# Who reads the projected keys out of PSUM: VectorE in place of ScalarE, in the node units without a fused group

### What does this kernel compute?

```python
def _mha(q, k, v, wq, wk, wv, wo):
    qh = (q @ wq).reshape(B, S, H, dh)
    kh = (k @ wk).reshape(B, S, H, dh)
    vh = (v @ wv).reshape(B, S, H, dh)
    scores = jnp.einsum('bqhd,bkhd->bhqk', qh, kh) / jnp.sqrt(dh)
    attn = jax.nn.softmax(scores, axis=-1)
    return jnp.einsum('bhqk,bkhd->bqhd', attn, vh).reshape(B, S, d) @ wo

for c in range(NUM_NOD):                          # six nodes, D = 1024, H = 8
    q = ew[c, 0] * (nodes[in_q] @ We[eq] + be[eq])
    k = ew[c, 1] * (nodes[in_k] @ We[ek] + be[ek])
    v = ew[c, 2] * (nodes[in_v] @ We[ev] + be[ev])
    o = _mha(q, k, v, Wq[c], Wk[c], Wv[c], Wo[c])
    nodes[c] = act_w[c] * o + q
...
x = x + s * g      # s: the first attention layer, g: silu of the nodes' output
```

### What does the change do?

In node units without a fused group the projected keys are read out of `pF` by VectorE in `k_out` (a `tensor_scalar` multiply or add), no longer by ScalarE (an `activation`). These evictions count on a semaphore of their own, `k_evict_by_vector`, and who waits for keys picks the right one. In the first attention layer (`"l"`) and in units with a fused group all stays as it was. VectorE's eviction stands in its program where the squares of the keys stood, just ahead of them.

```diff
+    def k_by_vector(u):
+
+        return fused(u) is None
...
+    kvv = tally("k_evict_by_vector")
...
-                for t in (kmm, kev, ksq, knm, knx):
+                for t in (kmm, kvv if k_by_vector(u) else kev, ksq, knm, knx):
...
+    def wait_k(eng, u):
+
+        if u in kvv.at:
+            eng.wait_ge(kvv.sem, kvv[u])
+        else:
+            eng.wait_ge(kev.sem, kev[u])
...
                     if qt == 0 and (tag, h, 3) in k_unit:
-                        t.wait_ge(kev.sem, kev[k_unit[(tag, h, 3)]])
+                        for b in range(4):
+                            if (tag, h, b) in k_unit:
+                                wait_k(t, k_unit[(tag, h, b)])
...
                 k0, u0 = users[i - 1]
-                e0 = {"q": qev, "k": kev, "F": fev, "b": bev}[k0]
+                if k0 == "k":
+                    wait_k(t, u0)
+                    return
+                e0 = {"q": qev, "F": fev, "b": bev}[k0]
                 t.wait_ge(e0.sem, e0[u0])
...
-                if tag != "l" and "k" in groups(u) and p == groups(u)["k"][-1][0] + 1:
+                if tag != "l" and "k" in groups(u) and not k_by_vector(u) and p == groups(u)["k"][-1][0] + 1:
                     s.wait_ge(kmm.sem, kmm[u])
...
                     if kt == 0:
                         kev.tell(s.activation(dst, pF, AF.Copy, scale=root(0)), u)
                     else:
-                        if kt != tag and (kh_, kb) == (0, 0):
-                            s.wait_ge(bev.sem, bev[(tag, *divmod(FIRST_FUSED + 16, 4))])
                         kev.tell(s.activation(dst, pF, AF.Identity, bias=k_bias(kt, kh_)), u)
...
-            v.wait_ge(kev.sem, kev[u])
+            elif k_by_vector(u):
+                kt = k_beside[u][0]
+                v.wait_ge(kmm.sem, kmm[u])
+                if kt != u[0] and (h, b) == (0, 0):
+                    v.wait_ge(bev.sem, bev[(u[0], *divmod(FIRST_FUSED + 16, 4))])
+                if kt == 0:
+                    kvv.tell(v.tensor_scalar(dst, pF, root(0), None, ALU.mult), u)
+                else:
+                    kvv.tell(v.tensor_scalar(dst, pF, k_bias(kt, h), None, ALU.add), u)
+            wait_k(v, u)
             ksq.tell(v.tensor_tensor(sqb[:, QW:2 * QW], dst, dst, ALU.mult), u)
```

### Where does the old version spend its time?

The page is one execution under the profiler, slowest core; times in us unless marked ns, Lnnn a source line. Parts: engine busy times, 40 slices in busy tenths (PEclk is TensorE's granted clock), DMA queues, the critical chain, the costliest instruction groups (busy, mean ns, idle before and its releaser), DMA issues.

```text
span 4119.7 us, 69128 instructions; the slowest of 8 cores (4115.1 to 4119.7 us)
## 1 busy us (share of the span) xinstructions
PE 3900.5 (95%) x20317; PEld 1718.1 (42%) x20317; DVE 2254.7 (55%) x4640; ACT 2610.7 (63%) x2961; POOL 125.1 (3%) x177
## 2 busy tenths in 40 slices
PE   6888899999999999999999999999999999999996
PEld 3222234444444444444444444444444443444433
DVE  4567641666623666425666236665246664256666
ACT  3678843888805889216889008886128893149995
POOL 1000000000000000000000000000000000000001
PEclk9999999999999999999999999999999999999998
DMA  7300115213144012354031353031250041400416
GB/s 149 42 1 1 22 44 87 32 16 52 32 81 61 18 24 38 85 85 66 16 56 27 103 67 48 17 51 27 62 82 15 19 89 33 87 11 6 81 33 103
DMA packets 188759, 202.73 MB, mean 49 GB/s; under 512 B 131718, under 2 KB 131894, under 8 KB 187704
## 3 DMA queue, kind: packets, MB, share of 16 engines
q0 software_dynamic: 47824, 99.63, 16.9%
q1 hardware_dynamic: 140352, 98.59, 10.4%
q10 hardware_dynamic: 232, 0.10, 0.0%
HBM read 234.98 MB, written 62.91 MB: 72 GB/s over the span
## 4 chain that ended last, share of the span: by engine, by line
PE 77%; issue 10%; ACT 8%; DVE 3%; DMA 1%; ACTq 0%; DVEq 0%; POOL 0%; POOLq 0%
PE pt L623 15%; PE pt L826 13%; PE pt L597 11%; PE pt L844 11%; PE pt L525 9%; PE pt L533 6%; ACT att L1093 5%; PE pt L932 3%; PE pt L630 3%; PE pt L695 1%; ACT lnt L1049 1%; PE pt L718 1%; ACT slots L1093 1%; DMA wu<-aWv 1%; PE pt L860 1%
## 5 line engine op out<-in xcount | busy, mean ns | idle before, releaser
L1093 ACT ACTIVATE att<-pt,negM 128x1024 bf16<-128x1024 f32 x1536 | 1647.2, 1114 | 446.0 <-PE pt L826 236.7
L826 PE MATMUL pt<-qh,kh 128*128 128x512 bf16 x3072 | 912.3, 379 | 59.7 <-ACT att L1093 55.4
L844 PE MATMUL pt<-att,slots 128*128 128x512 bf16 x3072 | 912.9, 379 | 4.3 <-ACT att L1093 2.5
L1488 DVE TENSOR_TENSOR tre<-att 128x1024 bf16<-128x1024 bf16 x768 | 528.6, 688 | 252.5 <-ACT att L1093 231.9
L826 PEld LDWEIGHTS pt<-qh,kh 128*128 128x128 bf16 x3072 | 283.1, 97 | 466.0 <-issue 168.2
L525 PE MATMUL pt<-slots,wx 128*128 128x512 bf16 x1792 | 460.9, 380 | 2.2 <-DVE stat L1369 1.1
L1491 DVE TENSOR_TENSOR tre<-tre 128x1024 bf16<-128x1024 bf16 x576 | 398.7, 692 | 61.8 <-DVE tre L1488 2.3
L844 PEld LDWEIGHTS pt<-att,slots 128*128 128x128 bf16 x3072 | 276.3, 97 | 297.5 <-issue 12.4
L533 PE MATMUL pt<-slots,ksl 128*128 128x512 bf16 x1536 | 390.7, 378 | 0.0
L1026 ACT ACTIVATE slots<-pt,beT 128x1024 bf16<-128x1024 f32 x56 | 62.5, 1115 | 509.3 <-PE pt L623 509.3
L1093 ACT ACTIVATE slots<-pt,negM 128x1024 bf16<-128x1024 f32 (+1 forms) x320 | 297.6, 986 | 89.8 <-PE pt L695 73.4
(11 more groups left out here) (180 smaller groups left out, 3445.5 us busy)
## 6 DMA issues: line engine op xcount, KB each, us to landing
slots<-n_sp SPq DMA_DIRECT2D x40, 512.0 KB, 14.3
wv<-fWe POOLq DMA_DIRECT2D x24, 512.0 KB, 18.8
wx<-fWq POOLq DMA_DIRECT2D x24, 512.0 KB, 8.8
wu<-fWv POOLq DMA_DIRECT2D x24, 512.0 KB, 14.8
wu<-fWo POOLq DMA_DIRECT2D x24, 512.0 KB, 10.6
n_sp<-slots SPq DMA_DIRECT2D x24, 512.0 KB, 2.6
wek_sp<-fWe POOLq DMA_DIRECT2D x5, 2048.0 KB, 30.3
wv<-fWk POOLq DMA_DIRECT2D x20, 512.0 KB, 8.8
```

Source lines behind the costliest of these rows:

```text
L826: m = t.matmul(out[:, r * 512:(r + 1) * 512], kh[:, hb * T + kc * 128:hb * T + (kc + 1) * 128], qbuf(u), start=True, stop=True)
L844: m = t.matmul(pO[ui % 2], sl(Aof[tag], kc * 1024 + h * 128, 128), a[:, r * 512:(r + 1) * 512], start=(kc == 0), stop=(kc == 15))
L1093: exd.tell(s.activation(a, src, AF.Exp, bias=negM[:, nm:nm + 1], scale=0.125 if tag == "l" else 1.0), (u, p))
L1488: trd.tell(v.tensor_tensor(part if k else whole, tile(i - 1), tile(i), ALU.add), seq[i])
```

### How long did it take before?

| | before |
|---|---|
| median of 3 runs | 4121.38 us |
| profiled execution: its own time / its span | 4121.21 us / 4119.7 us |
| spans of the 8 cores | 4115.1 to 4119.7 us |
| mean granted clock of the cores | 0.992 to 0.993 |
| TensorE matmuls busy | 3900.5 us (95%) |
| ScalarE busy | 2610.7 us (63%) |
| VectorE busy | 2254.7 us (55%) |
| exponentials of the nodes (L1093, 1536 of them) | 1647.2 us, 1114 ns each |

### Did it help?

The kernel needs nearly the same time, 0.19% more.

The kernel became 0.2% slower. The median of 20 runs is 4128.45 us, beside 4121.99 us for the kernel before; the ratio is 1.0019, with a 95% interval of 1.001 to 1.0028. Some executions of either kernel run with one die at a lower clock and are left out of the ratio; without them the medians are 4127.4 and 4121.2 us, and all medians further down are of such undisturbed runs. The profiled execution took 4126.85 us, its span 4125.3 us.

The account below looks back on a forecast made before the run. In units without a fused group it took ScalarE as nearly full and TensorE as not full, held up by ScalarE's eviction. 102 units times 0.5 us gave 51 us, so 4070 us, range 4055 to 4100.

Parts of the forecast that it names:

- a gain of 0.5 us in each of the 102 units: Attention units without a fused group, nodes 0 to 5: most of a full 0.62 us gain stays, together 51 us.
- TensorE would close both its gaps: Node 5 unit: without ScalarE's 0.69 us eviction, TensorE recovers scores 0.40 us late and weight-load stalls of 0.86 and 0.34.
- a floor of 10.8 us a unit: TensorE: 12.5 us a unit in the fused stretch, less eight matmuls of 0.215 us; 0.6 us below 11.43.
- VectorE's late pair sum held the next exponential: Pair sum (L1488) ends about 0.8 us later, so the next unit's first exponential starts about when it does now.
- A unit in four has one reduction more and gains less: Among the 102 units, one in four has an additional reduction and a smaller gain; no size given.
- The price on VectorE: Key eviction on VectorE costs 0.75 us a unit, taken from its eviction of the same shape (L1419).
- its load: VectorE goes from 67.25 us busy in 100 to about 74, so it isn't full.
- The strongest rival named: Late pair sum holds the next exponential 0.1 us more than the eviction did, all 102 units: 4131 us; no separate chance.

### Why was the prediction wrong?

It forecast 4070 us (4055 to 4100), a gain of 0.5 us in each of the 102 units whose key eviction moved from ScalarE to VectorE. Measured was a ratio of 1.0019 (1.001 to 1.0028), 4127.4 us beside 4121.2: 6.2 us more, where 51 less were forecast. The miss of 57 us has two parts. With the evictions of one unit in each of five nodes, the unit with the bias matmuls, given back to ScalarE, the kernel was 2.2 us below the kernel before, where the other 97 evictions were to bring 48.5: some 46 us are gain that never came. The other 11 are the bias unit (2.5 of gain forecast, 8.4 of loss measured), which made the outcome a loss.

**The main cause of the kernel becoming slower, missed altogether: the unit with the bias matmuls.** In one unit of each of nodes 0 to 4, unit 19, TensorE makes 64 small bias matmuls in the same PSUM bank right after the keys, and must wait until the keys are read out. ScalarE had done that before TensorE got there. VectorE comes to it only behind the longest-key and longest-query reductions, so TensorE stood still for 1.14 us, and in 32 of 40 cases (five nodes, eight cores) the granted clock then fell: 0.89 on average over the 15 us around it on one core, 1.00 before the change. Units 19 and 20 lost 13.2 us in the five nodes. With only these five evictions given back to ScalarE the kernel took 4117.7 us, 2.2 below the kernel before as measured beside it, where the full change was 6.2 above, and behind this unit the clock stayed at 1.00. The interval of that run's ratio (0.9958 to 1.0013) does not tell it from the kernel before. The prediction spoke of the 102 units as alike; it priced the move by a unit of node 5, which has no such matmuls, and never asked who waits for the shared bank.

What the clock alone took: in the first node it fell behind unit 19 on one core and not on another of the same execution, and from unit 19 to the node's end they needed 150.3 and 148.9 us. A fall costs about 1.4 us. The page "TensorE: Matmul & The Clock Gate" of the Trainium skill says, in the section "What's actually happening", that the clock has two levels, 1.2 and 2.4 GHz; the traces of the kernels before and after agree, each granted clock recorded there is 0.5 or 1.0 of full speed.

**Why the gain did not come: 0.5 us a unit was forecast, and 0.17 came inside a head.** This is the greater part of the miss. A unit inside a head went from 11.42 to 11.25 us, 0.17. The step that failed is that TensorE would close both its gaps and come near a floor of 10.8 us a unit, taken from the stretch with fused groups by subtracting eight matmuls. There TensorE has side work in steps 6 and 7 while an exponential runs; without a fused group it has not. After the change ScalarE idles 0.30 us for the scores of step 6, and TensorE 0.23 us for the exponential made of them: each waits for the other's latency, and neither is late. That the eviction's 0.69 us stood ahead of the wait did not make all of the wait its own: from the exponential of step 4 to that of step 6 it took 2.56 us with the eviction and 2.40 without. The rows before the change could have warned: TensorE was busy for 96.34 us in 100, so it idled 0.42 us in a unit of 11.43, less than the gain that was forecast.

That VectorE's late pair sum held the next exponential was forecast, and so was that this would cost little inside a head. Both held: with the eviction moved ahead of the reductions the exponential followed within 0.10 us, and the unit stayed at 11.25 us. That the wait between TensorE and ScalarE in steps 6 and 7 is what remains was read from the timeline; no run took it away.

**"A unit in four has one reduction more and gains less": the sign was wrong.** The last unit of a head went from 11.53 to 12.00 us, and this cancels the gain of the three others (3 x 0.17 against 0.47). VectorE's chain is what comes last there. Taking out only the added waits of TensorE left these units at 12.0 us, while moving the eviction ahead of the reductions (with the bias unit's on ScalarE) brought them to 11.71. Giving the eviction of these units back to ScalarE brought them to 11.77, but the next unit grew from 11.1 to 11.4.

**Not seen in the diff: three more waits at each new head.** TensorE now waits once for each of a head's four key blocks, where it waited for the last alone. Where VectorE is late they are hidden; where it isn't they cost 0.3 to 0.4 us together. With only unit 19's eviction moved, the heads' last units of node 5 went from 11.53 to 11.84 us though no eviction in them had moved. With VectorE's eviction moved ahead, one wait per semaphore took the kernel from 4111.2 to 4105.8 us.

**What held.** The price on VectorE (0.75 us forecast, 742 ns measured, against 687 on ScalarE) and its load (74 us busy in 100 forecast, 72.63 measured). The page "VectorE: DVE Perf Modes" of the Trainium skill says in its specifications that ScalarE sits closer to PSUM and VectorE closer to SBUF; these two durations agree with it.

The strongest rival named, 4131 us through a late pair sum in all 102 units, lies near the measured time by luck: the late pair sum made only the heads' last units longer, and the bias unit, which no rival named, made up the rest.

### What carries over to other kernels?

When work moves to another engine, list every instruction that waits for it, in every kind of unit, and look at where the new engine stands in its own order at that moment: five of 102 places turned this outcome into a loss. Hold a forecast gain against the idle time that the rows show: 0.42 us a unit of idle TensorE could hardly give 0.5. A floor for one stretch can't be had from another by subtracting matmuls, if the ones taken away were what covered a latency. Of several waits on counters that only grow, keep the last one per counter: the others cost time on the engine whose queue they stand in.

### What was not expected of the hardware?

- A wait that is already satisfied is not free on TensorE. From the end of the exponential to the first scores of a unit (core 4 of each execution) it took 0.25 us with two waits, 0.36 with three (a new head, kernel before), 0.57 with five and 0.67 to 0.77 with six (new heads of node 5 after the change, for which the last key eviction lay 11 us back): about 0.1 us for each added wait. With the evictions of node 5 left on ScalarE and only the waits added it was the same, 0.67 to 0.76 with six.
- A wait of 1.14 us and 64 one-column matmuls behind it (1.74 us) were followed by a fall of the granted clock in 32 of 40 cases. Behind the same 64 matmuls without the wait it fell in none of 40, before the change or with this unit's eviction put back on ScalarE.
- The profile put the wait of the first scores at a new head down to the key eviction by VectorE, which by the program they don't need: they began 0.1 us after its end by chance. In node 5 with none of its evictions moved and only the waits added, a new head's scores waited 0.85 us, put down to an exponential.
